# Ten tables in the first pair, split by rounding, in a recommender tower

## The diff under test

- The first pair is worked like the others: ten lookups and 17 gathers a tile.
- All ten tables are split ahead of the first pair's lookups. ScalarE rounds the table by copying it into the matmul's type (`fp32r`), VectorE subtracts the rounded part; the mask is gone. Three buffers hold loaded tables instead of two.
- The first two features' ids for the one-hot blocks of pair 0 come straight from the input, as 32-bit integers, and no longer through the narrowed copy in HBM.
- The ids of the second pair's first tile are loaded ahead of tables 8 and 9 and the weights, those of its second tile ahead of the wait for the first pair's Gram products and the load of `w2`.
- The second half of layer 1 moves from behind lookup 4 to behind the last transposes, ahead of the Gram products.

```diff
-NOH, NOH0 = 10, 7
+NOH = 10
+RAW = 3
@@ block.sync
             def load_table(f):
-                wait(sp, s_rest, f - 1)
+                wait(sp, s_rest, f + 1 - RAW)
...
+            def load_next_ids(p, s):
+                for g in range(TG):
+                    sp.wait_ge(s_rows[s][g], gathered(p, g))
+                load_ids(p + 1, s)
...
             load_table(0)
+            src = ids_t[0:EARLY, 0:PAIR].rearrange("(o f) b -> o f b", o=1)
+            sp.dma_start(ide[:, :, :], src.to_broadcast([P, EARLY, PAIR])).then_inc(s_early, 16)
             load_table(1)
             load_ids(0, 1)
-            for f in range(2, NOH0):
+            for f in range(2, 8):
+                load_table(f)
+            load_next_ids(0, 0)
+            for f in range(8, NOH):
                 load_table(f)
             # w1s, b1s, b2s
...
-            load_table(NOH0)
-
-            sp.wait_ge(s_g, 1)
-            load_table(NOH0 + 1)
-            load_table(NOH0 + 2)
+            load_next_ids(0, 1)
+
             sp.wait_ge(s_g, 2)
             sp.dma_start(w2s[:, :, :], w2.rearrange("(c p) n -> p c n", p=P)).then_inc(s_wts, 16)
             sp.dma_start(w3s[:, :], w3).then_inc(s_wts, 16)
-            step(0)
...
@@ block.vector
             def split_table(f):
-                dve.tensor_scalar(u.bitcast(i32), w.bitcast(i32), UPPER, None, ALU.bitwise_and).then_inc(s_up, 1)
-                dve.wait_ge(s_up, f + 1)
-                dve.tensor_tensor(tab[f][:, 1, :, :], w, u, ALU.subtract).then_inc(s_rest, 1)
+                dve.wait_ge(s_round, f + 1)
+                dve.tensor_tensor(tab[f][:, 1, :, :], raw[f % RAW][:, 0:KT[f], :], tab[f][:, 0, :, :].bitcast(fp32),
+                                  ALU.subtract).then_inc(s_rest, 1)
...
@@ block.scalar
-            def copy_upper(f):
-                act.wait_ge(s_up, f + 1)
-                act.activation(tab[f][:, 0, :, :], upper[:, 0:KT[f], :], ACT.Copy).then_inc(s_upc, 1)
+            def round_table(f):
+                act.wait_ge(s_raw[f % RAW], 32 * (f // RAW + 1))
+                act.activation(tab[f][:, 0, :, :], raw[f % RAW][:, 0:KT[f], :], ACT.Copy).then_inc(s_round, 1)
...
             act.wait_ge(s_idsu, 16)
-            load_onehot_ids(0, 0, EARLY, s_early)
             load_onehot_ids(0, EARLY, IDA, s_idb[0])
-            load_onehot_ids(0, IDA, NOH0, s_idb[1])
+            load_onehot_ids(0, IDA, NOH, s_idb[1])
             act.wait_ge(s_zero, 4)
             first_step()
...
@@ block.tensor
             def first_step():
-                lookup(0, 0)
-                for g in range(TG):
-                    transpose_rows(0, 0, g, True)
-                    lookup(0, g + 1)
-                transpose_rows(0, 1, 0, True)
-                lookup(0, NOH0 - 1)
+                for f in range(NOH):
+                    if f > 0:
+                        transpose_rows(0, (f - 1) // TG, (f - 1) % TG)
+                    lookup(0, f)
                 gram_products(0, 0)
-                for g in range(1, TG):
-                    transpose_rows(0, 1, g, True)
+                transpose_rows(0, 1, TG - 1)
                 gram_products(0, 1)
             def step(p):
...
                 lookup(p, 4)
-                layer1(p - 1, 1)
                 lookup(p, 5)
...
                 transpose_rows(p, 1, 4)
+                layer1(p - 1, 1)
                 gram_products(p, 0)
```

More of the change, by code:

```diff
@@ L13 @@
 NPAIR = BATCH // PAIR
-NOH, NOH0 = 10, 7
+NOH = 10
 ONEHOT = sorted(range(NF), key=lambda f: ROWS[f])[:NOH]
 GATHER = [f for f in range(NF) if f not in ONEHOT]
+NG = len(GATHER)
+ORDER = GATHER + ONEHOT
 KR = 125
@@ L24 @@
 PARTS = 2
-UPPER = -1 << 12
+RAW = 3
 IDA = 5
@@ L28 @@
 IDS = NOH * BATCH // P
-FG = 4
 SIZE = [4, 4, 3, 3, 3]
-SIZE0 = [4, 4, 4, 4, 4]
 TG = len(SIZE)
[L35 to L38, removed]
+AT = [sum(SIZE[:g]) for g in range(TG)]
 RING = 5
@@ L74, in lookup_number, with block_slot @@
 def lookup_number(p, f):
[L76 to L91, removed]
+    return p * NOH + f
+def block_slot(f, half):
+    return (2 * f + half) % RING
+assert 2 * NOH % RING == 0 and NOH % 2 == 0
 def dlrm_tower(nc, ids, ids_t, ids_u, dense, tables, w1, b1, w2, b2, w3, out):
@@ L103, in sem @@
             return ctx.enter_context(nc.semaphore(name))
-        rows = [sb(f"rows{s}", [P, TG * FG, D], fp32) for s in range(2)]
+        rows = [sb(f"rows{s}", [P, NG, D], fp32) for s in range(2)]
         emb2 = sb("emb", [P, 2, EMB], fp32)
@@ L109, in dlrm_tower @@
         emb_w = emb2[:, :, 0:P * NF].rearrange("p s (b f) -> p s f b", f=NF)
-        raw = sb("raw", [KR, 2, KMAX, D], fp32)
         tab = [sb(f"tab{f}", [KR, PARTS, KT[f], D], fp32r) for f in range(NOH)]
@@ L118, in dlrm_tower @@
         idb = sb("idb", [P, NOH, PAIR], u16)
+        ide = sb("ide", [P, EARLY, PAIR], i32)
+        ide16 = ide[:, :, :].bitcast(u16).rearrange("p f (b h) -> p f b h", h=2)
         rown_i = sb("rown_i", [KR, sum(sorted(set(KT)))], i32)
@@ L126, in dlrm_tower @@
         h1, h2 = h12[:, 0:H1 // P, :], h12[:, H1 // P:, :]
-        upper = h12[0:KR, :, :].rearrange("p c b -> p (c b)")[:, 0:KMAX * D].rearrange("p (t d) -> p t d", d=D)
+        raw = [sb(f"raw{i}", [KR, KMAX, D], fp32) for i in range(RAW - 1)]
+        raw.append(h12[0:KR, :, :].rearrange("p c b -> p (c b)")[:, 0:KMAX * D].rearrange("p (t d) -> p t d", d=D))
         y = sb("y", [P, 2 * NPAIR], fp32)
@@ L158, in dlrm_tower @@
         s_xf = sem("lookups_copied")
-        s_raw = [sem(f"table_loaded{i}") for i in range(2)]
-        s_up = sem("tables_masked")
+        s_raw = [sem(f"table_loaded{i}") for i in range(RAW)]
+        s_round = sem("tables_rounded")
         s_rest = sem("tables_rest_made")
-        s_upc = sem("tables_upper_copied")
         s_wts = sem("weights_loaded")
@@ L175, in gathered @@
         def gathered(p, g):
-            return p * (16 * SIZE[g]) + 16 * SIZE0[g]
+            return p * (16 * SIZE[g]) + 16 * SIZE[g]
         def group(p, s, g):
@@ L189, in load_table @@
             def load_table(f):
-                wait(sp, s_rest, f - 1)
+                wait(sp, s_rest, f + 1 - RAW)
                 src = tables[ONEHOT[f]].rearrange("(p t) d -> p t d", t=KT[f])
                 for a, b in ((0, WIDE), (WIDE, KR)):
-                    sp.dma_start(raw[a:b, f % 2, 0:KT[f], :], src[a:b]).then_inc(s_raw[f % 2], 16)
+                    sp.dma_start(raw[f % RAW][a:b, 0:KT[f], :], src[a:b]).then_inc(s_raw[f % RAW], 16)
+            def load_next_ids(p, s):
+                for g in range(TG):
+                    sp.wait_ge(s_rows[s][g], gathered(p, g))
+                load_ids(p + 1, s)
             load_ids(0, 0)
@@ L214, in _ @@
             sp.dma_start(w3s[:, :], w3).then_inc(s_wts, 16)
-            def step(p):
+            with sp.Fori(1, NPAIR - 1) as p:
                 for s in range(2):
-                    for g in range(TG):
-                        sp.wait_ge(s_rows[s][g], gathered(p, g))
-                    load_ids(p + 1, s)
-            step(0)
-            with sp.Fori(1, NPAIR - 1) as p:
-                step(p)
+                    load_next_ids(p, s)
             sp.wait_ge(s_la, 6)
@@ L230, in _, with gather @@
         def _(pool):
-            def gather(p, s, first=False):
+            def gather(p, s):
                 pool.wait_ge(s_idx[s], p * 16 + 16)
@@ L236, in gather @@
                     pool.sem_inc(s_free, 1)
-                    for j in range((SIZE0 if first else SIZE)[g]):
-                        f = FEATS0[g][j]
+                    for j in range(AT[g], AT[g] + SIZE[g]):
+                        f = GATHER[j]
                         pool.indirect_dma_start(
-                            out=rows[s][:, FG * g + j, :], out_offset=None, in_=tables[f][:, :],
+                            out=rows[s][:, j, :], out_offset=None, in_=tables[f][:, :],
                             in_offset=bass.IndirectOffsetOnAxis(ap=idx[s][:, f:f + 1], axis=0),
@@ L250, in _ @@
             for s in range(2):
-                gather(0, s, True)
+                gather(0, s)
             with pool.Fori(1, NPAIR) as p:
@@ L277, in make_onehot @@
                     wait(dve, s_used, n * 2 + (half + 1 - RING))
-                    slot = block_slot(p, f, half)
+                    slot = block_slot(f, half)
                     for i in range(KT[f] // 2):
                         t = half * (KT[f] // 2) + i
-                        ins = dve.tensor_scalar(onehot[slot][:, i, :], idb[0:KR, f, :],
+                        these = ide16[0:KR, f, :, 0] if first and f < EARLY else idb[0:KR, f, :]
+                        ins = dve.tensor_scalar(onehot[slot][:, i, :], these,
                                                 rown[:, tcol[KT[f]] + t:tcol[KT[f]] + t + 1], None, ALU.is_equal)
@@ L298, in pack_inputs, with step @@
                 dve.tensor_copy(zin[s][:, 0:NZ].rearrange("p (a k) -> p a k", a=NF), diagonal).then_inc(s_z, 1)
-            def step(p, first, last):
```

(50 more changed lines are left out.)

## The computation

```python
# ids: 2048 x 27; tables: 1,000 to 125,000 rows of 128 floats
e = jnp.stack([tbl_0[ids[:, 0]], ..., tbl_26[ids[:, 26]]], axis=1)   # 2048 x 27 x 128
inter = jnp.einsum('bnd,bmd->bnm', e, e)
i, j = jnp.triu_indices(27, k=1)
z = inter[:, i, j]                                                   # 2048 x 351
h = jnp.concatenate([z, dense_ctx], axis=1)                          # 2048 x 367
h = jnp.maximum(h @ W_top1 + b_top1, 0.0)                            # 512
h = jnp.maximum(h @ W_top2 + b_top2, 0.0)                            # 256
y = h @ W_top3
```

## Where the time went without the edit

| what | value |
| --- | --- |
| median of 3 runs | 420.14 us (419.72 to 420.23) |
| profiled execution, its own time | 421.39 us |
| its span | 419.6 us |
| TensorE busy | 349.1 us (83%) |
| VectorE, ScalarE, GpSimd busy | 258.4, 171.5, 271.1 us |
| mean of one mask, one copy of the masked part, one subtraction (ten each) | 0.77, 1.15, 1.33 us |
| one-hot instruction in the first 85 us, mean | 0.384 us, waits included; 8 or 10 for a table |
| Gram products of the fifth step (p = 4), first tile | start at 263.71 us, after 0.63 us of waiting for ScalarE's copy of the last lookup |
| one half of layer 1 (12 matmuls), full clock | 2.76 us |

### Profiler output for the unedited kernel

One profiled execution on the slowest core, in us unless ns is written; L12 is line 12 of the kernel. 1 busy time (PEld: TensorE's weight loads), 2 busy tenths in 40 slices (PEclk: granted clock), 3 DMA queues, 4 the chain that ended last, 5 costly groups with the idle time before them and its releaser, 6 DMA issues.

```text
span 419.6 us, 14835 instructions
## 1 busy us (share of the span) xinstructions
PE 349.1 (83%) x6194; PEld 324.9 (77%) x6194; DVE 258.4 (62%) x751; ACT 171.5 (41%) x244; POOL 271.1 (65%) x286
## 2 busy tenths in 40 slices
PE   0567723078977899999999999899999999999997
PEld 0556613077976899889997999799978998899986
DVE  2799564036862387729791879378845885497121
ACT  1266143034531165407450646244524653265422
POOL 6777750377777777777777777777777777770000
PEclk9996876569989699999999999999999999999999
DMA  6659451222342232323242314233312332230000
GB/s 148 174 150 237 85 161 25 76 57 54 61 81 53 61 83 56 83 50 87 54 83 54 87 50 85 54 57 80 86 50 58 83 78 61 53 81 12 1 2 1
DMA packets 26995, 30.92 MB, mean 74 GB/s; under 512 B 10417, under 2 KB 20913, under 8 KB 26978
## 3 DMA queue, kind: packets, MB, share of 16 engines
q0 software_dynamic: 8896, 18.24, 16.7%
q10 hardware_dynamic: 12576, 5.22, 8.0%
q1 hardware_dynamic: 5506, 7.23, 6.6%
HBM read 30.61 MB, written 0.05 MB: 73 GB/s over the span
## 4 chain that ended last, share of the span: by engine, by line
PE 69%; POOL 15%; issue 9%; DMA 4%; ACT 2%; SPq 0%; POOLq 0%; DVE 0%
PE xb L499 32%; POOL rows L239 15%; PE gb L519 12%; PE mb L538 7%; PE mb L546 6%; PE tb L507 6%; DMA idx<-ids 2%; DMA rows<-tbl,idx 2%; PE mb L554 2%; ACT emb L341 1%; PE mb L530 1%; PE xb L606 1%; PE mb L630 0%; PE tb L606 0%; PE gb L606 0%
## 5 line engine op out<-in xcount | busy, mean ns | idle before, releaser
L239 POOL DMA_INDIRECT rows<-tbl,idx x278 | 270.3, 972 | 106.2 <-issue 103.1
L281 DVE TENSOR_SCALAR onehot<-idb,rown 125x256 fp32r<-125x256 uint16 x674 | 208.0, 383 | 56.8 <-PE xb L499 45.4
L499 PE MATMUL xb<-onehot,tab 125*128 125x256 f32 x1348 | 191.3, 298 | 19.4 <-DVE onehot L281 19.4
L499 PEld LDWEIGHTS xb<-onehot,tab 125*128 125x128 f32 x1348 | 176.3, 201 | 21.0 <-issue 20.0
L349 ACT ACTIVATE emb<-tb 128x384 f32<-128x384 f32 (+1 forms) x80 | 89.1, 1114 | 40.9 <-PE tb L507 40.4
L341 ACT ACTIVATE emb<-xb 128x256 f32<-128x256 f32 x77 | 53.2, 691 | 65.4 <-PE xb L499 65.4
L507 PE MATMUL tb<-ident,rows 128*128 128x128 f32 x278 | 47.2, 290 | 31.7 <-DMA rows<-tbl,idx 31.5
L519 PE MATMUL gb<-emb 128*32 128x27 f32 x4096 | 55.5, 198 | 15.9 <-ACT emb L341 5.2
L519 PEld LDWEIGHTS gb<-emb 128*32 128x32 f32 x4096 | 46.5, 111 | 27.8 <-issue 25.5
L290 DVE STREAM_TRANSPOSE zrow<-gb 128x864 f32<-128x864 f32 x16 | 17.3, 1082 | 77.3 <-PE gb L519 73.0
L507 PEld LDWEIGHTS tb<-ident,rows 128*128 128x128 f32 x278 | 34.8, 150 | 34.7 <-issue 21.8
(11 more groups left out here) (42 smaller groups left out, 73.4 us busy)
## 6 DMA issues: line engine op xcount, KB each, us to landing
idb<-ids_u ACTq DMA_DIRECT2D x14, 320.0 KB
rows<-tbl,idx POOLq DMA_INDIRECT x278, 2.6
raw<-tbl SPq DMA_DIRECT2D x6, 448.0 KB
raw<-tbl SPq DMA_DIRECT2D x4, 560.0 KB
w1s<-w SPq DMA_DIRECT2D x1, 512.0 KB, 5.8
w2s<-w SPq DMA_DIRECT2D x1, 512.0 KB, 7.8
raw<-tbl SPq DMA_DIRECT2D x6, 52.0 KB
raw<-tbl SPq DMA_DIRECT2D x4, 65.0 KB
```

Source lines behind the costliest of these rows:

```text
L239: pool.indirect_dma_start(out=rows[s][:, FG * g + j, :], out_offset=None, in_=tables[f][:, :], in_offset=bass.IndirectOffsetOnAxis(ap=idx[ ...
L281: ins = dve.tensor_scalar(onehot[slot][:, i, :], idb[0:KR, f, :], rown[:, tcol[KT[f]] + t:tcol[KT[f]] + t + 1], None, ALU.is_equal)
L499: ins = pe.matmul(bank[:, 0:PAIR], tab[f][:, part, t, :], onehot[slot][:, i, :], start=(t == 0 and part == 0), stop=(t == KT[f] - 1 and pa ...
```

## Timing with the edit

Change in run time: -4.3%.

| what | before | after |
| --- | --- | --- |
| median | 419.93 us (418.05 to 420.23, 4 runs) | 401.43 us (398.9 to 403.35, 4 runs) |
| ratio to before, 95% interval | | 0.9565 (0.949 to 0.9639) |
| profiled execution: its time, its span | 421.39, 419.6 us | 403.25, 401.4 us |

The kernel became 18.5 us faster; 392.5 was forecast, and the median lies above the range's upper end of 400. Where single executions of a kernel took over 1.5% longer than its fastest, its ratio goes by the others.

The account below looks back on a forecast made before the run. TensorE was taken to bound the loop, 42.6 us busy of a 44.0 us step. Savings of 12 (restart), 10 (second step), 2 (third step) and 4 (half layer) sum to 28 us, giving 392.5 us, range 387 to 400.

Parts of the forecast that it names:

- The hole and what closes it: TensorE's gap between first and second pair, 69.6 to 86.25 us; GpSimd would gather on without pause, some 28 us earlier.
- The first pair's end: Last gathers, lookup 9 and its copy, two Gram products of about 4.7 us: end near 66 us, hardly earlier than before.
- the first one-hot block: Start of the first pair: stays near 13.5 us, as ScalarE still waits for the stored ids before it rounds.
- The chain of subtractions and blocks: VectorE in the first pair: about 3.7 us per small table, 4.5 per large; 13.5 + 21 + 18 gives 52 us.
- The load of w2: Still issued after the second Gram products, taking 7.8 us, so TensorE resumes near 74.5 us, not 66; 12 us saved.
- The second step: Second pair's step, half its gathers landed: about 46 us, low clock at its start included, instead of 57; 10 us saved.
- the 2 us forecast back there: Third step: it took 2 us over the 44 us of a step, expected back.
- The half layer: Moved half layer fills the 0.63 us wait ahead of the Gram products: about 0.6 in each of seven steps, 4 in all.
- VectorE kept up: In the steps with the moved half layer, VectorE finishes its blocks over a microsecond before they are needed.
- The ten-table first pair: First pair without the mask: its end near 66 us, hardly earlier than the 69.6 us of before.
- 12 us at the restart: TensorE resuming with the second pair near 74.5 us instead of 86.25, set by w2: 12 us saved.

## Afterwards

### Why the forecast of 392.5 us was too low

The kernel became faster mainly because the second pair's row ids no longer wait behind other transfers. With the id loads put back behind the weights the changed kernel took 414.2 us (ratio to before 0.984); with the id loads alone moved, in the kernel before, three runs took 404.2 to 405.5 us (0.9615) and two 410.3 and 410.6. The full change gave 0.9565, and 0.9453 when timed again.

- **The hole and what closes it: right.** It was forecast that GpSimd would go on without a pause, some 28 us earlier. The second pair's first gather moved from 79.8 to 47.2 us, and TensorE's second step no longer waits for a gather.
- **The first pair's end: the term that failed first.** The end of the first pair's Gram products was put at 66 us and came at 75.3. Of these 9.3 us, 2.5 were lost at the start: the first one-hot block started at 16.0 us and not at 13.5. ScalarE waited for the stored ids before its first rounding, as forecast, but their store landed at 11.1 us and no longer at 9.0, while more table loads were under way (that these delay it was not tried). The chain of subtractions and blocks then took 39.3 us, against 39 forecast. Another 5.1 us were lost in the two Gram products, which took 14.5 us instead of 4.7 each: TensorE stood still in them for 1.63 us, 0.31 us and, ahead of the very last matmul, 4.24 us. In the kernel before each took 4.7 to 4.8 us with one such wait, of 1.03 and 1.30 us. With a 320 KB broadcast of one-hot ids moved out of these products that last wait fell from 4.65 to 1.76 us. The same broadcast runs in the kernel before, but there it is issued at 68.64 us, when the last part of the products is about to start. The remaining 1.7 us lie ahead of and between the products.
- **The load of w2: right as a mechanism, wrong in size.** That w2, still held for the Gram products, sets the restart was shown by taking its wait away: TensorE resumed at 74.8 us, at once, and the time fell to 394.0 us. It cost 4.7 us of waiting, not the 7.8 that a landing took before, where it was issued 1.0 us behind that id broadcast. That its nearness to the broadcast made it slow there was not tried. The restart came at 79.9 us instead of 74.5: 6.3 us saved, not 12.
- **The second step: forecast 46 us, measured 50.55.** In another execution of the same kernel it took 46.17. Between them lies TensorE's clock: in the slower one the granted clock fell from 1.0 (2.4 GHz) to 0.5 (1.2 GHz) after waits of 1.48 and 1.43 us inside the Gram products, and the second low stretch reached into the third step (45.14 us against 42.73), so the 2 us forecast back there came to 0.3. TensorE was busy 3.35 us longer in the second step and 2.34 us in the third; the rest of the second step's 4.4 us are longer waits. The forecast allowed for a low clock at the step's start alone. So it was partly luck on which side of 400 us the time fell: the second timing, 397.2 us, lies inside the range, but it too is 4.7 us above the forecast, with the same late restart.
- **Two figures were off on the kernel before itself.** Its third step took 45.45 us, 1.45 over 44 and not 2, and 57 less 46 is 11 and not 10. Together that is half a microsecond and explains nothing of the miss.
- **The half layer: right, a little low.** Moving half of layer 1 ahead of the Gram products was to fill a wait of 0.6 us in each step, 4 us in all. With it put back the steps took 43.4 to 43.7 us instead of 42.55, about 1.0 more each: 0.51 of the wait and 0.48 of longer Gram products; 5 us by the spans. VectorE kept up, as forecast: from the fourth step to the seventh TensorE's lookups show no wait for a one-hot block.
- **The ten-table first pair** was counted as hardly earlier at its end. It ends 5.7 us later. Whether that costs time is open: the ids ahead with ten tables and no half layer took 408.3 to 411.75 us, the ids ahead with the old first pair 404.2 to 410.6, and the gains of the ids (16 us) and of the half layer (5 us) add up to about the whole (18.5 us, and 22.7 when timed again).

The forecast's sum, 12 us at the restart, 10 and 2 in the second and third step and 4 behind, was 28; it became 6.3 + 6.0 + 0.3 + 5.5 = 18.1. What decides whether the clock falls stays open: it fell after a wait of 1.48 us in one execution and of 1.03 us in another, and stayed up after 1.15 and 1.24 us in two more.

### What to carry to other kernels

A small load that a whole engine depends on belongs ahead of everything in its queue that waits: here that order was worth 16 us of 420. When such a hole is closed, go through what else the next stage waits for; the next in line (here the weights, 4.7 us) takes over at once, and it is worth moving as well (3.2 to 7.4 us here). And a stretch of many tiny matmuls should not be priced by its matmuls alone: the waits for instructions inside it count too, and a wide broadcast beside it lengthened one of them from 1.8 to 4.65 us.

### What the runs showed of the hardware

TensorE's instructions come in blocks, and the blocks can come late. The first pair's last Gram products run as 127, 128 and 1 matmuls with waits put down to issue between them. A matmul has a weight load of its own, so 128 are 256 instructions; the page of the profile counts 12 instruction packets with 0.20 MB. Ahead of the very last matmul such a packet starts between 72.7 and 72.8 us, when a 320 KB broadcast has landed, and TensorE goes on at 75.02; without that broadcast it starts between 69.2 and 69.3 us, and TensorE goes on at 71.89. From 176 to 346 us, where the loop over the pairs repeats, the queue moves no packet, and the products of the sixth step show no such wait. The Trainium skill ("Runtime: NRT & Kernel Launch", Instruction fetch mechanics) says that a sequencer fetches its instructions by its own DMA queue in 16 KiB blocks of 256, and that the cost of a block boundary is mostly hidden. The size of the blocks agrees with this trace; hidden the cost is not in the first pair's products, with waits of 0.2 to 2.4 us over these runs, and of 3.2 to 4.65 us where the broadcast is in flight.

The granted clock of two executions of one kernel need not agree: 0.76 against 1.00 at 116 to 120 us and 0.54 against 1.00 at 128 to 132 us, with 5.7 us more busy time of TensorE in the second and third step. The Trainium skill ("TensorE: Matmul & The Clock Gate", Part 1: The HAM clock gate) says of a kernel's start that the number of matmuls at the low clock varies from run to run of the same kernel. These two profiles show such a difference in the middle of a kernel.
